# A vision tower's delta rule stage: two triangular inverses are placed by VectorE and ScalarE instead of by way of DRAM

## The chip, the cores and the metric

The kernel runs on the 8 cores of one Trainium2 chip. Each core has four images of the batch of 32 and all of the weights; the cores exchange nothing. The time is that of the slowest core, in microseconds (us). Each core has five engines with a queue each: TensorE (PE, whose weight loads the profile lists apart as PEld), VectorE (DVE), ScalarE (ACT), GpSimd (POOL) and SyncE (SP), which issues the DMAs. An engine works through its queue in order; semaphores order the engines against each other.

## The reference, cut to what matters

The tower makes an edge image, then runs a first attention and a small feed-forward layer, then a second attention with a delta rule and a mixture of eight experts. The change lies in the delta rule:

```python
def step(S, inp):
    q_t, k_t, v_t, b_t = inp
    v_new = (v_t - einsum('bhd,bhdm->bhm', k_t, S)) * b_t[..., None]
    S = S + einsum('bhd,bhm->bhdm', k_t, v_new)
    o_t = einsum('bhd,bhdm->bhm', q_t, S)
    return (S, o_t)
```

for 256 tokens and 16 heads of 16 channels per image. The kernel takes the tokens in chunks of 32. Within a chunk the recurrence is a triangular system, so that for each image, head and chunk a 32x32 unit triangular matrix has to be inverted: 128 of them per image. The inverses are then applied to the weighted keys (W) and to the values (V).

## The kernel before

The program has three stages: the front (edges, first attention, projections), the delta rule (`delta_rule`), and the back (the experts). The delta rule stage has its order written out by hand, one list for each engine; nothing is scheduled by a tool.

**Inverting.** The 128 matrices of an image lie one to a partition, a "lane". `multiply` and `subtract` do 31 steps of substitution. Image 0 is done by DVE alone, in PSUM (`p_pair`); image 1 by POOL, in SBUF (`d_lane_y1`); images 2 and 3 together by DVE (slots 31 to 61 of `substitute`), in PSUM (`p_ab`).

**Placing.** PE needs the inverses as 32x32 blocks of wide matrices (`inv[0]` = `d_inverse_wide`, `inv[1]` = the tile `head_then_expert_weights0`), zero outside the blocks. For images 0 and 1 the lanes go by DRAM: for image 0 ACT first copies PSUM to SBUF (`y_out`), SP stores the lanes (`store`) to the scratch `scr_lanes_y` and fetches them back in another order with four DMAs (`place`). For images 2 and 3, DVE transposes 32x32 squares (`turn_lanes`) and ACT copies the blocks with four copies of 32 partitions each (`blocks`).

**Applying.** On PE, W (`apply(n, 0, part)`) fills `p_pair`; ACT copies the even heads out (w, `applied_w`), DVE adds the odd ones (`w_ready`); then PE does V in the same banks, ACT v (`applied_v`), DVE `v_ready`; then PE turns V over (T) and ACT copies it (t).

**The scores.** Meanwhile PE makes 32 masked score blocks, eight per image (`scores(n, i)`, m = 8n + i, two matmul records each on line 1860), in two PSUM banks by turns, of which ACT copies each out (`qk_out`, line 1739) and POOL masks it. Before the scores of an image's half ACT spreads q over heads in eight copies (`q_one_head(n, c)`, line 1732). The tables `FIRST_PE`, `FIRST_ACT` and `FIRST_DVE` say behind which score, copy or substitution slot each step of applying images 0 and 1 stands. `clear_second` zeroes `inv[1]` (line 1760).

The join is in `update` for the first chunk, the first step of the recurrence over chunks: `if p == 0: pe.wait_ge(s_qk, NB * GROUPS)`, that is, all 32 copies. On line 1927 it begins with a matmul with zeros. All that follows (the recurrence, images 2 and 3, the back) stands behind it on PE.

Of the kernel before, what the change touches and what calls it, by code (L numbers as in the profile page):

```python
# [22 lines left out]
CH = 32  # L23
# [1337 lines left out]
def delta_rule(nc, NB, shared, banks, path, lead, wide, wo_h2, loads):  # L1361
# [10 lines left out]
    Y_IN, Y_OUT = {2: 1, 3: 2}, {0: 3}  # L1372
    CLEARED = 4
    assert QUADS * MB == P and CT * HB == H and GROUPS % CT == 0
    lanes_y = nc.dram_tensor("scr_lanes_y", (NB, QUADS, MB, CH, CH), f32, kind="Internal").ap()
    with ExitStack() as ctx:
# [27 lines left out]
        stored_from = [lane_k[0], lane_y[1]]  # L1404
        lanes_turned = {n: last_two[:, n - 2, :, :] for n in (2, 3)}
# [31 lines left out]
        s_yst = sem("d_lane_y_stored")  # L1437
        s_iw = sem("d_inverse_wide_loaded")
# [90 lines left out]
        def _(sp):  # L1529
# [7 lines left out]
            def store(n):  # L1537

                if n == ON_POOL:
                    sp.wait_ge(s_inv[n], 2 * STEPS)  # L1540
                else:
                    sp.wait_ge(s_y, Y_OUT[n])
                sp.dma_start(lanes_y[n].rearrange("i m s t -> (i m) s t"), stored_from[n][:, :, :]
                             ).then_inc(s_yst, 16)

            def place(n):

                sp.wait_ge(s_yst, 16 * (n + 1))
                if n == 0:
                    sp.wait_ge(s_eye, 5)  # L1550
                else:
                    sp.wait_ge(s_y, CLEARED)
                for c in range(QUADS):
                    rows = slice(c * CH, (c + 1) * CH)
                    sp.dma_start(inv[n % 2][rows, :, rows], lanes_y[n, c].rearrange("m s t -> s m t")
                                 ).then_inc(s_iw, 16)

# [58 lines left out]
        def _(dve):  # L1616
# [80 lines left out]
            def normed(n):  # L1697
# [27 lines left out]
        def _(sc):  # L1725
# [121 lines left out]
        def _(pe):  # L1847
# [15 lines left out]
            def apply(n, i, part):  # L1863


                if part == 0:
                    if i == 0:
                        if n < 2:
                            pe.wait_ge(s_iw, 16 * QUADS * (n + 1))
                        else:  # L1870
                            pe.wait_ge(s_block, QUADS * (n - 1))
                        if n == 1:
                            pe.wait_ge(s_v, 1)
                        elif n == 2:
                            pe.wait_ge(s_yT, 2)
# [508 lines left out]
```

## Time and profile before

| what | value |
|---|---|
| runs, median (lowest to highest) | 608.07 us (606.51 to 608.43) |
| profiled execution, its own time | 608.07 us |
| its span on the slowest core | 606.3 us |
| spans of the eight cores | 598.0 to 606.3 us |
| busy: PE, DVE, ACT, POOL | 526.2, 350.6, 215.1, 167.2 us |

The span goes from the first to the last instruction of the slowest core; the time is the device's. In a timeline a row gives the start, the duration, the line, the tiles written and read, how many instructions are merged in the row, and in brackets how long the engine had been idle and what released it.

### The profile page before, as it was taken

The page shows a single profiled execution, that of the slowest core. Times are in us where ns is not written, and L with a number is a line of the kernel's source. Part 1 is how long each engine was busy: PE and PEld are TensorE (multiplying, and loading weights), DVE is VectorE, ACT ScalarE, POOL GpSimd, SP SyncE. Part 2 cuts the span into 40 slices and gives each one's busy share as a digit, 9 for nine tenths or more (in the row PEclk, how much of TensorE's full clock was granted, in tenths as well). Part 3 has the DMA queues.
Part 4 walks back from the last instruction along what each step waited for, and adds up shares of the span by engine and source line. Part 5 has one row for each costly group of instructions (what it writes and reads, how often), then busy time and mean ns, then how long its engine had stood idle before and what let it go on. Part 6 is the DMA issues. An engine that isn't in the chain of part 4 may idle for free. (4 is left out here: it accounts for less than half of the span.)

```text
span 606.3 us, 9105 instructions; the slowest of 8 cores (598.0 to 606.3 us)
## 1 busy us (share of the span) xinstructions
PE 526.2 (87%) x3658; PEld 389.3 (64%) x3658; DVE 350.6 (58%) x774; ACT 215.1 (35%) x359; POOL 167.2 (28%) x195
## 2 busy tenths in 40 slices
PE   9999988989987987877777588897976999999997
PEld 7776655656655755655553154386765788888885
DVE  6253576854898277748899986464364233343422
ACT  0025324411622241243595867560022222222221
POOL 0200100308042601505278899900000120201100
PEclk9998899989999869987957678899899699999999
DMA  5602001000000000000054522003600000000000
GB/s 147 175 1 54 1 1 54 1 1 18 2 1 18 1 0 2 18 1 17 36 104 106 99 68 47 0 2 89 191 1 2 18 18 18 17 18 1 5 15 17
DMA packets 43835, 21.00 MB, mean 35 GB/s; under 512 B 30591, under 2 KB 42385, under 8 KB 43793
## 3 DMA queue, kind: packets, MB, share of 16 engines
q1 hardware_dynamic: 43572, 20.36, 13.1%
q8 instruction: 29, 0.48, 0.3%
q10 hardware_dynamic: 221, 0.06, 0.1%
q14 instruction: 13, 0.11, 0.1%
HBM read 15.17 MB, written 5.24 MB: 34 GB/s over the span
## 5 line engine op out<-in xcount | busy, mean ns | idle before, releaser
L2280 PE MATMUL m_pH<-lanes_then_lead_in,head_then_expert_weights 128*128 128x256 f32 x256 | 62.9, 390 | 0.0
L54 POOL TENSOR_TENSOR idle_pool<-idle_pool 1x1 f32<-1x1 f32 x14 | 4.8, 342 | 204.5 <-DVE ln_mv L784 202.9
L2289 PE MATMUL m_pY<-head_then_expert_weights,m_hid 128*128 128x256 f32 x256 | 60.3, 379 | 0.0
L2184 DVE SCALAR_TENSOR_TENSOR m_acc<-m_pY,m_gate,m_acc 128x256 f32<-128x256 f32 x56 | 24.5, 480 | 59.7 <-PE m_pY L2289 59.7
L2225 ACT ACTIVATE m_hid<-m_pH,m_bi 128x256 f32<-128x256 f32 x64 | 26.8, 470 | 82.9 <-PE m_pH L2280 82.9
L2280 PEld LDWEIGHTS m_pH<-lanes_then_lead_in,head_then_expert_weights 128*128 128x128 f32 x256 | 48.8, 195 | 7.7 <-issue 1.3
L2289 PEld LDWEIGHTS m_pY<-head_then_expert_weights,m_hid 128*128 128x128 f32 x256 | 48.4, 190 | 6.5
L818 DVE TENSOR_TENSOR att<-p_ab,causal 128x768 f32<-128x768 f32 x32 | 30.5, 952 | 31.3 <-PE p_ab L1200 31.1
L1594 POOL TENSOR_TENSOR d_qk_causal<-d_qk_causal,causal 128x512 f32<-128x512 f32 x32 | 39.3, 1261 | 0.0
L1200 PE MATMUL p_ab<-feats 64*128 64x256 f32 (+1 forms) x256 | 31.1, 363 | 7.1 <-DVE att L818 7.1
L1200 PEld LDWEIGHTS p_ab<-feats 64*128 64x128 f32 x256 | 23.1, 195 | 18.9 <-DVE att L818 9.4
L54 POOL TENSOR_TENSOR m_idle_pool<-m_idle_pool 1x1 f32<-1x1 f32 x4 | 0.7, 183 | 115.4 <-DVE m_mv L382 115.4
L1040 ACT ACTIVATE fsq<-p_ab,sqscale 128x1024 f32<-128x1024 f32 x16 | 17.8, 1115 | 35.2 <-PE p_ab L1181 35.2
L1135 PE MATMUL p_c<-idle_pe 128*128 128x256 f32 x120 | 30.2, 393 | 0.0
L1860 PE MATMUL p_d<-head_then_expert_weights,qkv_of_images 128*128 128x512 f32 x32 | 22.2, 783 | 6.3 <-ACT d_qk_causal L1739 6.0
L1860 PE MATMUL p_c<-head_then_expert_weights,qkv_of_images 128*128 128x512 f32 x32 | 22.1, 779 | 5.3 <-ACT d_qk_causal L1739 5.3
L1732 ACT ACTIVATE head_then_expert_weights<-qkv_of_images,head_sum 128x256 f32<-128x256 f32 x64 | 26.3, 496 | 0.0
L1135 PE MATMUL p_ab<-idle_pe 128*128 128x256 f32 x96 | 26.3, 437 | 0.0
L1334 PE MATMUL p_pair<-xT,w 128*128 128x256 f32 x96 | 24.6, 409 | 0.9 <-ACT xT L1101 0.7
L1135 PEld LDWEIGHTS p_ab<-idle_pe 128*128 128x128 f32 x96 | 20.9, 222 | 5.8 <-issue 2.4
L1135 PEld LDWEIGHTS p_c<-idle_pe 128*128 128x128 f32 x120 | 21.5, 189 | 4.2
L902 DVE SCALAR_TENSOR_TENSOR yc<-raw,cwh,yc 128x256 f32<-128x256 f32 x54 | 24.1, 515 | 0.0
(290 smaller groups left out, 1073.8 us busy)
## 6 DMA issues: line engine op xcount, KB each, us to landing
head_then_expert_weights<-in_w_in SPq DMA_DIRECT2D x1, 2048.0 KB, 12.2
head_then_expert_weights<-in_w_dn SPq DMA_DIRECT2D x1, 2048.0 KB, 17.7
xin<-in_x SPq DMA_DIRECT2D x12, 132.0 KB
xin<-in_x SPq DMA_DIRECT2D x24, 65.0 KB
scr_lanes_k<-d_kk_of_chunks SPq DMA_DIRECT2D x3, 512.0 KB, 3.6
scr_h<-h SPq DMA_DIRECT2D x4, 256.0 KB, 2.2
lanes_then_lead_in<-scr_lanes_k SPq DMA_DIRECT2D x8, 128.0 KB, 3.9
d_squares<-scr_lanes_k SPq DMA_DIRECT2D x8, 128.0 KB, 3.7
```

Of the source, the lines that this page charges most:

```text
L818: nc.vector.tensor_tensor(att[:, w % 2, :, :], psc[:, :, 0:T + P], causal[:, :].unsqueeze(1).to_broadcast([P, 2, T + P]), ALU.mult).then_i ...
L902: last = nc.vector.scalar_tensor_tensor(yc[:, o, :], raw[:, o, k:k + T], cwh[:, o, k:k + 1], yc[:, o, :], ALU.mult, ALU.add)
L1135: mm(dst, idle_pe[:, T:T + P], idle_pe[:, 0:T], start=True, stop=True)
L1200: last = mm(psc[:, i, cols], feats[rows, 1, PAIR_OF[w], keys], feats[rows, 0, PAIR_OF[w], queries], start=True, stop=True)
L1334: last = mm(pf[:, r % 2, o * T:(o + 1) * T], w1[:, k, (2 * r + o) * P:(2 * r + o + 1) * P], xT3[:, k, :], start=(k == 0), stop=(k == CT - 1))
L1594: TT(heads, heads, causal[:, 0:P].unsqueeze(1).to_broadcast([P, GH, P]), ALU.mult).then_inc(s_mq, 1)
L1732: last = A(q_head[:, c, h, :], q[n][:, c, :], ACT.Copy, scale=head_sum[:, h:h + 1])
L1860: mm(bank_of(m)[:, :], k[n][:, c, half], q_head[:, c, h:h + GH, half], start=True, stop=True).then_inc(s_g, 1)
L2184: last = nc.vector.scalar_tensor_tensor(acc[:, t, :], pY[e % 2][:, t, :], gate[parity][:, t, e:e + 1], (acc if e else h3[parity])[:, t, :] ...
L2225: last = A(hid[:, e % 2, c, :], pH[e % 2][:, c, :], ACT.Gelu_apprx_tanh, bias=bi[:, e, c:c + 1])
L2280: last = mm(pH[e % 2][:, f, :], wi[:, e, c, f * P:(f + 1) * P], xT[parity][:, c, :], start=(c == 0), stop=(c == CT - 1))
L2289: last = mm(pY[e % 2][:, t, :], hid[:, e % 2, c, t * P:(t + 1) * P], wd[:, e, c, :], start=(c == 0), stop=(c == CT - 1))
```

## The change

For images 0 and 1 too, DVE now turns the lanes (`turn_lanes`) and ACT copies the blocks (`blocks`). `y_out`, `store`, `place`, their semaphores and the scratch in DRAM are gone. DVE turns image 0 behind substitution slot 30 (the last of image 0) and image 1 behind slot 47. ACT copies image 0's blocks behind `qk_out(7)`, where `y_out(0)` stood, and image 1's behind `qk_out(19)`. The tables move: W, V and T of image 0 two scores forward, those of image 1 one score back; on DVE w and v of image 0 two slots forward.

```diff
-        FIRST_PE = {11: ("W", 0), 13: ("V", 0), 16: ("T", 0), 19: ("W", 1), 21: ("V", 1), 25: ("T", 1)}
...
-        FIRST_DVE = {43: ("w", 0), 46: ("v", 0), 51: ("w", 1), 54: ("v", 1)}
+        FIRST_PE = {9: ("W", 0), 11: ("V", 0), 14: ("T", 0), 20: ("W", 1), 22: ("V", 1), 26: ("T", 1)}
...
+        FIRST_DVE = {41: ("w", 0), 44: ("v", 0), 51: ("w", 1), 54: ("v", 1)}
...
-            for n in range(2):
-                store(n)
-                place(n)
...
             def turn_lanes(n):
-                if n == 2:
-                    dve.wait_ge(s_inv[TOGETHER], 2 * STEPS)
-                nc.vector.transpose(lanes_turned[n].rearrange("p m t -> p t m"), lane_y[TOGETHER][:, n - 2, :, :].rearrange(
-                    "p s t -> p t s")).then_inc(s_yT, 1)
+                if n <= TOGETHER:
+                    dve.wait_ge(s_inv[n], 2 * STEPS)
+                lanes = lane_y[n] if n < TOGETHER else lane_y[TOGETHER][:, n - TOGETHER, :, :]
+                nc.vector.transpose(lanes_turned[n].rearrange("p m t -> p t m"), lanes.rearrange("p s t -> p t s")
+                                    ).then_inc(s_yT, 1)
...
+            between.update({STEPS - 1: (turn_lanes, 0), STEPS + 16: (turn_lanes, 1)})
...
             def blocks(n):
-                sc.wait_ge(s_yT, n - 1)
-                sc.wait_ge(s_wvp, 2 * (n - 1))
+                sc.wait_ge(s_yT, n + 1)
+                if n == 0:
+                    sc.wait_ge(s_eye, 5)
+                elif n == 1:
+                    sc.wait_ge(s_y, CLEARED)
+                else:
+                    sc.wait_ge(s_wvp, 2 * (n - 1))
                 for i in range(QUADS):
                     rows = slice(i * CH, (i + 1) * CH)
                     A(inv[n % 2][rows, :, rows], lanes_turned[n][rows, :, :], ACT.Copy).then_inc(s_block, 1)
...
                 if m == GROUPS - 1:
-                    y_out(0)
+                    blocks(0)
+                if m == 2 * GROUPS + 3:
+                    blocks(1)
...
                     if i == 0:
-                        if n < 2:
-                            pe.wait_ge(s_iw, 16 * QUADS * (n + 1))
-                        else:
-                            pe.wait_ge(s_block, QUADS * (n - 1))
+                        pe.wait_ge(s_block, QUADS * (n + 1))
```

What the queues look like at three places. ACT first, from behind `qk_out(7)` to v0; `d_qk_causal` are the score copies, `p_pair,parity` the w and v steps, `causal` is `clear_second`. Before:

```order
L1756 ACTIVATE lanes_then_lead_in0<-p_pair 128x1024
L1732 ACTIVATE ne_head_then_expert_weights1<-qkv_of_images,head_sum 128x256 x8
L1739 ACTIVATE d_qk_causal1<-p_d 128x512
L1739 ACTIVATE d_qk_causal1<-p_c 128x512
L1760 ACTIVATE ne_head_then_expert_weights0<-causal 128x4096
L1739 ACTIVATE d_qk_causal1<-p_d 128x512
L1739 ACTIVATE d_qk_causal1<-p_c 128x512
L1768 ACTIVATE qkv_of_images<-p_pair,parity 128x512
L1739 ACTIVATE d_qk_causal1<-p_d 128x512
L1732 ACTIVATE ne_head_then_expert_weights1<-qkv_of_images,head_sum 128x256 x8
L1739 ACTIVATE d_qk_causal1<-p_c 128x512
L1768 ACTIVATE d_kk_of_chunks<-p_pair,parity 128x512
```
And with the change (line numbers are lower by up to 26):

```order
L1731 ACTIVATE d_inverse_wide<-lanes_then_lead_in0 32x32x32 x4
L1706 ACTIVATE ne_head_then_expert_weights1<-qkv_of_images,head_sum 128x256 x8
L1713 ACTIVATE d_qk_causal1<-p_d 128x512
L1713 ACTIVATE d_qk_causal1<-p_c 128x512
L1735 ACTIVATE ne_head_then_expert_weights0<-causal 128x4096
L1743 ACTIVATE qkv_of_images<-p_pair,parity 128x512
L1713 ACTIVATE d_qk_causal1<-p_d 128x512
L1713 ACTIVATE d_qk_causal1<-p_c 128x512
L1743 ACTIVATE d_kk_of_chunks<-p_pair,parity 128x512
```
The copy out of `p_pair` has become four block copies, and w0 and v0 stand ahead of `qk_out(10)` and of `q_one_head(2,0)`, where they stood behind.

ACT again, around the applying of image 1, from `qk_out(18)` to `q_one_head(3,1)`. Before:

```order
L1739 ACTIVATE d_qk_causal2<-p_d 128x512
L1739 ACTIVATE d_qk_causal2<-p_c 128x512
L1768 ACTIVATE qkv_of_images<-p_pair,parity 128x512
L1739 ACTIVATE d_qk_causal2<-p_d 128x512
L1732 ACTIVATE ne_head_then_expert_weights1<-qkv_of_images,head_sum 128x256 x8
L1739 ACTIVATE d_qk_causal2<-p_c 128x512
L1768 ACTIVATE d_kk_of_chunks<-p_pair,parity 128x512
L1739 ACTIVATE d_qk_causal2<-p_d 128x512
L1739 ACTIVATE d_qk_causal2<-p_c 128x512
L1732 ACTIVATE ne_head_then_expert_weights1<-qkv_of_images,head_sum 128x256 x8
```
And with the change:

```order
L1713 ACTIVATE d_qk_causal2<-p_d 128x512
L1713 ACTIVATE d_qk_causal2<-p_c 128x512
L1731 ACTIVATE ne_head_then_expert_weights0<-lanes_then_lead_in1 32x32x32 x4
L1713 ACTIVATE d_qk_causal2<-p_d 128x512
L1706 ACTIVATE ne_head_then_expert_weights1<-qkv_of_images,head_sum 128x256 x8
L1743 ACTIVATE qkv_of_images<-p_pair,parity 128x512
L1713 ACTIVATE d_qk_causal2<-p_c 128x512
L1713 ACTIVATE d_qk_causal2<-p_d 128x512
L1743 ACTIVATE d_kk_of_chunks<-p_pair,parity 128x512
L1713 ACTIVATE d_qk_causal2<-p_c 128x512
L1706 ACTIVATE ne_head_then_expert_weights1<-qkv_of_images,head_sum 128x256 x8
```
Four block copies stand behind `qk_out(19)`, and w1 and v1 one score copy later than before.

PE, from score 9 to V of image 0 and T; `g_ak_and_bv0` rows are W and V. Before:

```order
L1860 MATMUL p_c<-ne_head_then_expert_weights1,qkv_of_images 128x512
L1860 MATMUL p_d<-ne_head_then_expert_weights1,qkv_of_images 128x512
L1860 MATMUL p_c<-ne_head_then_expert_weights1,qkv_of_images 128x512
L1888 MATMUL p_pair<-d_inverse_wide,g_ak_and_bv0 32x128 x32
L1860 MATMUL p_d<-ne_head_then_expert_weights1,qkv_of_images 128x512
L1860 MATMUL p_c<-ne_head_then_expert_weights1,qkv_of_images 128x512
L1888 MATMUL p_pair<-d_inverse_wide,g_ak_and_bv0 32x128 x32
L1860 MATMUL p_d<-ne_head_then_expert_weights1,qkv_of_images 128x512
L1860 MATMUL p_c<-ne_head_then_expert_weights1,qkv_of_images 128x512
```
And with the change:

```order
L1837 MATMUL p_c<-ne_head_then_expert_weights1,qkv_of_images 128x512
L1862 MATMUL p_pair<-d_inverse_wide,g_ak_and_bv0 32x128 x32
L1837 MATMUL p_d<-ne_head_then_expert_weights1,qkv_of_images 128x512
L1837 MATMUL p_c<-ne_head_then_expert_weights1,qkv_of_images 128x512
L1862 MATMUL p_pair<-d_inverse_wide,g_ak_and_bv0 32x128 x32
L1837 MATMUL p_d<-ne_head_then_expert_weights1,qkv_of_images 128x512
L1837 MATMUL p_c<-ne_head_then_expert_weights1,qkv_of_images 128x512
L1837 MATMUL p_d<-ne_head_then_expert_weights1,qkv_of_images 128x512
L1876 MATMUL p_pair<-ident,d_kk_of_chunks 128x128 x4
```
W has moved ahead of scores 10 and 11, V ahead of scores 12 and 13.

## Rows read from the trace of the kernel before

**Rows 1.** The cores: span, and the granted clock of TensorE as a mean.
```profile
core 3: 606.3 us, clock 0.915
```

**Rows 2.** The chain that ended last, in order of time: start, us, what.
```profile
471.38 0.28 issue
```

**Rows 3.** Busy time of each engine between 332 and 390.6 us, core 3.
```profile
332.00:390.60 58.60, 44.15 (x318) 20.25 (x316) 43.06 (x91) 43.83 (x86) 55.62 (x68) 0.80 0.28 56
```

**Rows 4.** Timeline of ACT: start, us, engine, line, operation, count, idle time before.
```profile
340.62 1.02 ACT L1756 ACTIVATE lanes_then_lead_in<-p_pair 128x1024 f32<-128x1024 f32 x1
341.53 3.29 ACT L1732 ACTIVATE head_then_expert_weights<-qkv_of_images,head_sum 128x256 f32<-128x256 f32 x8
...
345.67 3.62 ACT L1760 ACTIVATE head_then_expert_weights<-causal 128x4096 f32<-128x4096 f32 x1
...
354.46 0.69 ACT L1768 ACTIVATE qkv_of_images<-p_pair,parity 128x512 f32<-128x512 f32 x1 [4.20 <-PE p_pair L1888]
...
356.90 3.29 ACT L1732 ACTIVATE head_then_expert_weights<-qkv_of_images,head_sum 128x256 f32<-128x256 f32 x8
```

**Rows 5.** Timeline of PE, same columns, core 3.
```profile
350.70 3.67 PE L1888 MATMUL p_pair<-d_inverse_wide,g_ak_and_bv 128*32 128x128 f32 x64 [2.33 <-DMA d_inverse_wide<-scr_lanes_y]
...
357.24 2.03 PE L1888 MATMUL p_pair<-d_inverse_wide,g_ak_and_bv 128*32 128x128 f32 x64
...
369.53 2.26 PE L1888 MATMUL p_pair<-head_then_expert_weights,g_ak_and_bv 128*32 128x128 f32 x64
...
382.68 1.12 PE L1860 MATMUL p_d<-head_then_expert_weights,qkv_of_images 128*128 128x512 f32 x2 [1.94 <-ACT d_qk_causal L1739]
...
385.28 1.91 PE L1860 MATMUL p_d<-head_then_expert_weights,qkv_of_images 128*128 128x512 f32 x2
386.99 1.09 PE L1860 MATMUL p_c<-head_then_expert_weights,qkv_of_images 128*128 128x512 f32 x2
...
388.84 1.05 PE L1860 MATMUL p_c<-head_then_expert_weights,qkv_of_images 128*128 128x512 f32 x2
390.67 1.09 PE L1927 MATMUL p_d<-d_inverse_wide,g_k_tok 32*128 32x512 f32 x2 [0.78 <-ACT d_qk_causal L1739]
```

**Rows 6.** Timeline of SyncE's DMA queue, issues.
```profile
341.67 0.35 SPq L1543 DMA_DIRECT2D scr_lanes_y<-lanes_then_lead_in  x1
344.73 2.86 SPq L1555 DMA_DIRECT2D d_inverse_wide<-scr_lanes_y  x4
...
360.37 2.48 SPq L1555 DMA_DIRECT2D head_then_expert_weights<-scr_lanes_y  x4
```

**Rows 7.** Timeline of DVE.
```profile
340.24 0.20 DVE L1526 TENSOR_TENSOR p_pair<-p_pair,d_lane_products 128x31 f32<-128x31 f32 x1
...
355.18 0.75 DVE L1633 SCALAR_TENSOR_TENSOR qkv_of_images<-p_pair,parity,qkv_of_images 128x512 f32<-128x512 f32 x1 [0.74 <-ACT qkv_of_images L1768]
...
392.69 0.69 DVE L1661 TENSOR_TENSOR d_state<-p_d,same_head 128x512 f32<-128x512 f32 x1 [8.41 <-PE p_d L1931]
393.30 1.95 DVE L1628 STREAM_TRANSPOSE d_squares<-p_ab 128x1024 f32<-128x1024 f32 x1
```

**Rows 8.** Timeline of ACT, later.
```profile
373.38 3.29 ACT L1732 ACTIVATE head_then_expert_weights<-qkv_of_images,head_sum 128x256 f32<-128x256 f32 x8
...
378.86 3.29 ACT L1732 ACTIVATE head_then_expert_weights<-qkv_of_images,head_sum 128x256 f32<-128x256 f32 x8
...
389.93 0.60 ACT L1739 ACTIVATE d_qk_causal<-p_c 128x512 f32<-128x512 f32 x1 [0.29 <-PE p_c L1860]
395.29 4.29 ACT L1752 ACTIVATE d_inverse_wide<-d_squares 32x1024 f32<-32x1024 f32 x4 [4.76 <-DVE d_squares L1628]
```

**Rows 9.** Timeline of POOL, the masks behind its substitution.
```profile
355.63 39.34 POOL L1594 TENSOR_TENSOR d_qk_causal<-d_qk_causal,causal 128x512 f32<-128x512 f32 x32
```

**Rows 10.** Timeline of PE on core 1.
```profile
347.53 2.02 PE L1888 MATMUL p_pair<-d_inverse_wide,g_ak_and_bv 128*32 128x128 f32 x64 [1.54 <-DMA d_inverse_wide<-scr_lanes_y]
...
382.35 1.09 PE L1927 MATMUL p_d<-d_inverse_wide,g_k_tok 32*128 32x512 f32 x2 [0.78 <-ACT d_qk_causal L1739]
```

More of the change, by code:

```diff
@@ L1371, in delta_rule @@
     TOGETHER = 2
-    Y_IN, Y_OUT = {2: 1, 3: 2}, {0: 3}
-    CLEARED = 4
+    Y_IN = {2: 1, 3: 2}
+    CLEARED = 3
     assert QUADS * MB == P and CT * HB == H and GROUPS % CT == 0
-    lanes_y = nc.dram_tensor("scr_lanes_y", (NB, QUADS, MB, CH, CH), f32, kind="Internal").ap()
     with ExitStack() as ctx:
@@ L1403, in delta_rule @@
         in_psum = {0: flat(banks["pair"][:, :, :]), 2: flat(banks["a"]), 3: flat(banks["b"])}
-        stored_from = [lane_k[0], lane_y[1]]
-        lanes_turned = {n: last_two[:, n - 2, :, :] for n in (2, 3)}
+        lanes_turned = spread_to
         lane_p = [sb("d_lane_products0", [P, 2 * (CH * CH // 4 + CH)]), sb("d_lane_products1", [P, CH * CH // 4 + CH])]
@@ L1436, in delta_rule @@
         s_inv = [sem(f"d_substitution_step{i}") for i in range(TOGETHER + 1)]
-        s_yst = sem("d_lane_y_stored")
-        s_iw = sem("d_inverse_wide_loaded")
         s_yT = sem("d_lane_y_turned")
@@ L1465, in place_of @@
             return c, a, g * GH
-        FIRST_PE = {11: ("W", 0), 13: ("V", 0), 16: ("T", 0), 19: ("W", 1), 21: ("V", 1), 25: ("T", 1)}
-        FIRST_ACT = {11: ("w", 0), 13: ("v", 0), 16: ("t", 0), 19: ("w", 1), 21: ("v", 1), 25: ("t", 1)}
-        FIRST_DVE = {43: ("w", 0), 46: ("v", 0), 51: ("w", 1), 54: ("v", 1)}
+        FIRST_PE = {9: ("W", 0), 11: ("V", 0), 14: ("T", 0), 20: ("W", 1), 22: ("V", 1), 26: ("T", 1)}
+        FIRST_ACT = {9: ("w", 0), 11: ("v", 0), 14: ("t", 0), 20: ("w", 1), 22: ("v", 1), 26: ("t", 1)}
+        FIRST_DVE = {41: ("w", 0), 44: ("v", 0), 51: ("w", 1), 54: ("v", 1)}
         BESIDE = ("L2 b2 y3,L3 b3 y3,y3,W20 W21,W22 W23,V20 V21 w2,V22 V23,W30 v2 W31,T2 W32,t2 W33,V30 w3 V31,V32 V33,v3 T3,t3",
@@ L1535, in spread @@
                                  ).then_inc(s_lk[n], 16)
-            def store(n):
-                if n == ON_POOL:
-                    sp.wait_ge(s_inv[n], 2 * STEPS)
-                else:
[L1542 to L1556, printed above, removed]
             def fetch(tile, src, done):
@@ L1752, in blocks @@
                     A(inv[n % 2][rows, :, rows], lanes_turned[n][rows, :, :], ACT.Copy).then_inc(s_block, 1)
-            def y_out(n):
-                sc.wait_ge(s_inv[n], 2 * STEPS)
-                A(stored_from[n].rearrange("p s t -> p (s t)"), in_psum[n], ACT.Copy).then_inc(s_y, 1)
             def clear_second():
@@ L1867, in apply @@
                     if i == 0:
-                        if n < 2:
-                            pe.wait_ge(s_iw, 16 * QUADS * (n + 1))
-                        else:
-                            pe.wait_ge(s_block, QUADS * (n - 1))
+                        pe.wait_ge(s_block, QUADS * (n + 1))
                         if n == 1:
@@ L1874, in apply @@
                         elif n == 2:
-                            pe.wait_ge(s_yT, 2)
+                            pe.wait_ge(s_yT, 4)
                         elif n == 3:
@@ L1898, in turn_v @@
                 if n == 2:
-                    pe.wait_ge(s_yT, 1)
+                    pe.wait_ge(s_yT, 3)
                 for c in range(CT):
```

## The prediction, made before the changed kernel ran

> **What bounds the kernel now.** The profiled execution took 608.07 us, the median of the three runs; the slowest core is core 3 with a span of 606.3 [rows 1], so 1.8 us lie outside the span and I carry them along. The chain that ended last is read first: its first piece stands at 471.38 [rows 2], in the last stage, where TensorE (PE) follows upon itself. Whatever is late when the delta rule stage hands over is late at the end, one for one. The change touches only that stage, between 332 and 391 us, so the second view is its busy time by engine [rows 3]: in 58.6 us PE is busy 44.2, VectorE (DVE) 43.1, ScalarE (ACT) 43.8, GpSimd (POOL) 55.6. No engine is full; the stretch is set by order and waits, and these are read from the timelines of ACT and PE.
>
> There the 32 scores run: PE makes score m, ACT copies it out (`qk_out(m)`), and since two banks take turns, score m waits for `qk_out(m-2)`. ACT also has `q_one_head` (8 copies, 3.29 us) at two places per image, and the steps of applying an inverse: W on PE, w on ACT, `w_ready` on DVE, V on PE (the same banks as W), v on ACT. All of it stands in one order per engine. For image 0 ACT waits 4.20 us for W0 [rows 4], and PE waits 2.33 us for W0's data from DRAM [rows 5]. The path of that data: ACT copies lanes from PSUM (ends 341.64) [rows 4], SyncE stores them at 341.67, fetches them back from 344.73 on [rows 6], and W0 starts at 350.70. Image 1's fetch is issued at 360.37 [rows 6], while W1 starts only at 369.53 behind scores [rows 5]: that transfer is hidden. The stage's join is the update at 390.67, which waits for the last `qk_out` (389.93 + 0.60) [rows 5, 8]. DVE finished its substitutions long before: it sat idle 8.41 us ahead of the first new state [rows 7].
>
> **The change, part by part.**
>
> *Removed.* `y_out(0)` on ACT: 1.02 as recorded, 0.91 from start to start, since the next record begins 0.11 before its end [rows 4]. Ten DMAs of SyncE; behind them on its queue stand two small fetches that nothing in this stage waits for: nothing.
>
> *DVE gets two turns.* The same shape is there for images 2 and 3: 1.95 us [rows 7]. Turn 0 follows the last substitution of image 0, which ends at 340.44 [rows 7], so it ends at about 342.4. This source is PSUM as in the known row. Turn 1 reads SBUF, for which there is no row; below, half the known time (1.0), above, one POOL mask more (39.34/32 = 1.23 [rows 9]), 3.2. It costs nothing either way: POOL's substitution, which it needs, is over at 355.6 [rows 9], the turn comes at about 365 to 367, and the copies it feeds at about 371 (below), so 4 us cover it. The DVE work behind both turns has the cover of the 8.41 us; 3.9 of it are spent.
>
> *ACT gets two groups of four block copies,* each 32x1024 as in image 2's group: 4.29 us a group [rows 8]. Its sources and targets differ only by tile; POOL and DVE now work beside it, but `q_one_head` takes 3.29 at 341.53 with both busy and 3.29 at 378.86 [rows 4, 8], so I see no surcharge. I take 4.29; as the low end 1.0, one copy's time, if the four overlapped, and as the high end 5.
>
> *PE moves W0 ahead of scores 10 and 11, V0 ahead of 12 and 13, and W1 and V1 one score back.*
>
> The sum is a replay of the three queues with these durations. A score at full clock costs PE 0.93 (two scores from 386.99 to 388.84), W or V 2.03, `w_ready` 0.75 [rows 5, 7]; an ACT record hands over 0.11 before its end. ACT is unchanged until 340.62. Then:
>
> - It waits 1.8 for turn 0 and copies blocks from 342.46 to 346.77. W0 can start at 346.8, 3.9 earlier than before.
> - But `q_one_head(1,1)` now starts at 346.8 instead of 341.53 (+5.2), and behind it come `qk_out(8)`, `qk_out(9)` and the 3.51 of `clear_second`. ACT reaches w0 at 354.43, where it was at 354.46: the 4.20 us of idle are used up, the early W0 is worth nothing to ACT, and `qk_out(10)` and `qk_out(11)`, which were done by then, still stand behind w0.
> - DVE makes w ready by 355.9; V0 starts at 355.97, 1.3 earlier than before. ACT moves `qk_out(10)` and `qk_out(11)`, waits 2.1 for V0, does v0 at 358.05 and `qk_out(12)` at 359.1, and starts `q_one_head(2,0)` at 359.55, not 356.90: **+2.65**.
> - `qk_out(19)` comes at 370.94; the blocks of image 1 take 371.4 to 375.7, `q_one_head(3,0)` starts at 376.2 instead of 373.38: **+2.8**. W1 runs beside it, but w1 stands behind it on ACT (379.40), V1 behind w1 on PE (380.94), v1 behind V1 on ACT (383.02): `q_one_head(3,1)` starts at 384.52 instead of 378.86, **+5.7**.
> - Scores 26 to 31 follow: `qk_out(31)` ends at 395.2, the update starts at 395.25 instead of 390.67, **+4.6**. That these last two differ is the clock: the replay had all its new part at full clock, the row did not.
>
> The clock is the other term. In this execution PE waited 2.33 ahead of W0 and ran it in 3.67 instead of 2.03; late scores took 1.91 instead of 1.09 [rows 5], a granted clock of 1.2 instead of 2.4 GHz. The same replay of the kernel before, with the half clock where the rows have it, ends at 390.71 against 390.67 in the trace; with full clock after score 6 it would end at 385.9. So this core lost 4.8 there. Core 1, at full clock in W0, needed 34.82 from W0 to the update [rows 10], core 3 39.97 [rows 5], a difference of 5.15: the size is right. In the replay of the change PE waits more often: 3.8 ahead of W0, 2.6 ahead of V0, 2.1 ahead of score 15, 2.7 ahead of score 18, 4.1 ahead of W1, 2.7 ahead of score 26. A half clock in W0 or W1 hides behind ACT's queue; in V0 it costs 1.7, in scores 18 and 19 1.5, in 27 and 28 1.6, in V1 1.7. I take V0 and the two pairs of scores: 4.8, as much as before. **Sum: 4.6 + 4.8 = +9.4**, or 617.5 us.
>
> The Trainium skill ("TensorE: Matmul & The Clock Gate", section "HAM oscillation — how this bites in real kernels") says that a TensorE which waits between bursts is throttled again and starts each next burst cold. That speaks against this change, and what it would make of it is the third rival.
>
> **The rivals.**
>
> *The early W0 carries through (faster).* If all behind W0 came with it, the gain would be 350.70 - 346.8 = 3.9 us: 604.2. For it: PE and ACT did wait for W0, and a store and a fetch in series are gone. Against it: the lane of ACT above, where blocks and `q_one_head(1,1)` eat the whole of it by w0. It decides once a group of blocks costs ACT less than some 1.5 us: with that price the full clock replay ends at the old 390.7, and below it the change is faster on this core if the clock holds. The row has 4.29. The Trainium skill ("DMA: Bandwidth & Descriptors", the fixed and variable cost components) gives each DMA about 2.0 us of fixed cost, so the two in series would by it be worth an estimated 4 us. The trace has 3.06 from store to fetch and 5.97 from fetch to W0 [rows 5, 6], more than that.
>
> *ACT swallows it (no change).* ACT is idle 58.6 - 43.8 = 14.8 us of the stretch [rows 3], and what is added is 2 x 4.29 - 0.91 + 1.8 of waiting = 9.5. Were the idle time free to use, the time would be 608. Against it: it is idle because it waits for scores whose banks it must itself empty, and only the 4.20 are a wait that the change removes.
>
> *Every new wait costs the clock.* With a half clock after each of the six waits the replay ends near 403, +12.5: 620.6. For it: the half clock of the late scores followed a wait of only 1.94 [rows 5]. Against it: on core 1, W0 ran in 2.02 after a wait of 1.54 [rows 10].
>
> **How the numbers follow.** Forecast, +4.6 to +11 (the clock kinder or as harsh as before): 0.70. Every wait costs, +11 to +14: 0.18. ACT swallows it, within 0.3% (1.8 us, about what a measurement can tell from no change): 0.06. W0 carries through, faster by more than 0.3%: 0.06. Predicted 617.5; the range goes from 611.5 (a group of blocks at 3 us and a full clock, +2 to +4.6, with some room) to 622 (the third rival and 1.5 for other cores' luck). Slower by over 0.3%: 0.88, same 0.06, faster 0.06.
>
> **What would show it.** Right: W0 starts 3 to 4 us earlier against the last row before it; ACT has no idle time ahead of w0, or little; the four block copies of L1731 take 4.3; `q_one_head(1,1)` starts 5 us later; DVE sits idle some 7 us ahead of the w of image 1; the update starts 5 to 12 us later; the last stage keeps its length. Wrong: block copies that overlap, an update at 391 or earlier, ACT idle for microseconds ahead of w0, or a last stage of another length.

## The result, and the profile after

The changed kernel took 620.1 us in the median of four runs (619.2 to 621.02), the kernel before 608.25 (606.51 to 610.37) on the same chip: a ratio of 1.0194, with a 95% interval of 1.0167 to 1.0221. It is slower by about 2%. In some executions a pair of cores or a whole die ran at a lower clock and took longer: these cores are not read, the times below leave such executions out, and so do the ratios but for a few on the second chip, which are therefore the weaker evidence. The profiled execution took 619.2 us, 11.1 more than that of the kernel before, and its span on the slowest core, core 3 again, is 617.4 against 606.3 [rows 1].

The timeline of PE on core 3 comes first (columns as in [rows 5]). It begins with score 7; the rows of line 1862 are W0, V0, W1 and V1, those of line 1837 scores.

```profile
338.07 2.08 PE L1837 MATMUL p_c<-head_then_expert_weights,qkv_of_images 128*128 128x512 f32 x2 [4.43 <-ACT d_qk_causal L1713]
...
346.81 3.31 PE L1862 MATMUL p_pair<-d_inverse_wide,g_ak_and_bv 128*32 128x128 f32 x64 [3.57 <-ACT d_inverse_wide L1731]
...
355.97 3.28 PE L1862 MATMUL p_pair<-d_inverse_wide,g_ak_and_bv 128*32 128x128 f32 x64 [3.36 <-DVE qkv_of_images L1606]
...
364.98 1.13 PE L1837 MATMUL p_c<-head_then_expert_weights,qkv_of_images 128*128 128x512 f32 x2 [2.10 <-ACT d_qk_causal L1713]
...
370.46 2.07 PE L1837 MATMUL p_d<-head_then_expert_weights,qkv_of_images 128*128 128x512 f32 x2 [2.54 <-ACT d_qk_causal L1713]
372.33 1.62 PE L1837 MATMUL p_c<-head_then_expert_weights,qkv_of_images 128*128 128x512 f32 x2
...
378.80 3.67 PE L1862 MATMUL p_pair<-head_then_expert_weights,g_ak_and_bv 128*32 128x128 f32 x64 [4.00 <-ACT head_then_expert_weights L1731]
382.40 1.78 PE L1837 MATMUL p_c<-head_then_expert_weights,qkv_of_images 128*128 128x512 f32 x2
384.02 1.02 PE L1837 MATMUL p_d<-head_then_expert_weights,qkv_of_images 128*128 128x512 f32 x2
384.97 2.03 PE L1862 MATMUL p_pair<-head_then_expert_weights,g_ak_and_bv 128*32 128x128 f32 x64
...
392.40 1.13 PE L1837 MATMUL p_d<-head_then_expert_weights,qkv_of_images 128*128 128x512 f32 x2 [2.54 <-ACT d_qk_causal L1713]
...
393.80 1.02 PE L1837 MATMUL p_c<-head_then_expert_weights,qkv_of_images 128*128 128x512 f32 x2
394.66 1.02 PE L1837 MATMUL p_d<-head_then_expert_weights,qkv_of_images 128*128 128x512 f32 x2
...
399.23 1.09 PE L1901 MATMUL p_d<-d_inverse_wide,g_k_tok 32*128 32x512 f32 x2 [0.78 <-ACT d_qk_causal L1713]
400.16 1.29 PE L1905 MATMUL p_d<-qkv_of_images,g_k_tok 32*128 32x128 f32 x8
401.38 2.93 PE L1981 MATMUL p_pair<-causal,ident 128*128 128x256 f32 x6
...
405.23 1.56 PE L1981 MATMUL p_pair<-causal,ident 128*128 128x256 f32 x6
```

W0 starts at 346.81 where it started at 350.70 [rows 5]; score 7 stands within 0.05 us of its place before, so the two axes can be laid on each other. The 3.9 us are there, and 1.3 of them are left at the next step: V0 starts at 355.97 against 357.24. Then W1 comes at 378.80 against 369.53, and the update at 399.23 against 390.67, **8.56 us later**. PE now waits for ACT or DVE ahead of W0, V0, score 15 (364.98), score 18 (370.46), W1 and score 26 (392.40). ACT's timeline tells why:

```profile
342.47 4.29 ACT L1731 ACTIVATE d_inverse_wide<-lanes_then_lead_in 32x1024 f32<-32x1024 f32 x4 [1.69 <-DVE lanes_then_lead_in L1601]
346.79 3.30 ACT L1706 ACTIVATE head_then_expert_weights<-qkv_of_images,head_sum 128x256 f32<-128x256 f32 x8
...
350.95 3.61 ACT L1735 ACTIVATE head_then_expert_weights<-causal 128x4096 f32<-128x4096 f32 x1
354.46 0.67 ACT L1743 ACTIVATE qkv_of_images<-p_pair,parity 128x512 f32<-128x512 f32 x1
...
359.31 0.69 ACT L1743 ACTIVATE d_kk_of_chunks<-p_pair,parity 128x512 f32<-128x512 f32 x1 [3.22 <-PE p_pair L1862]
...
361.16 3.29 ACT L1706 ACTIVATE head_then_expert_weights<-qkv_of_images,head_sum 128x256 f32<-128x256 f32 x8
...
374.48 4.27 ACT L1731 ACTIVATE head_then_expert_weights<-lanes_then_lead_in 32x1024 f32<-32x1024 f32 x4
...
379.40 3.30 ACT L1706 ACTIVATE head_then_expert_weights<-qkv_of_images,head_sum 128x256 f32<-128x256 f32 x8
382.61 0.67 ACT L1743 ACTIVATE qkv_of_images<-p_pair,parity 128x512 f32<-128x512 f32 x1
...
387.04 0.69 ACT L1743 ACTIVATE d_kk_of_chunks<-p_pair,parity 128x512 f32<-128x512 f32 x1 [1.37 <-PE p_pair L1862]
...
388.58 3.28 ACT L1706 ACTIVATE head_then_expert_weights<-qkv_of_images,head_sum 128x256 f32<-128x256 f32 x8
```

There is no bracket ahead of w0 (354.46): the 4.20 us of [rows 4] have been filled by the block copies (342.47) and by `q_one_head(1,1)`, which starts at 346.79 instead of 341.53. From there ACT is late by 4.26 (`q_one_head(2,0)`), 6.02 (`q_one_head(3,0)`) and 9.72 us (`q_one_head(3,1)`, 388.58 against 378.86) [rows 4, 8]. DVE, in the same stretch, has time:

```profile
340.48 1.96 DVE L1601 STREAM_TRANSPOSE lanes_then_lead_in<-p_pair 128x1024 f32<-128x1024 f32 x1
...
355.16 0.75 DVE L1606 SCALAR_TENSOR_TENSOR qkv_of_images<-p_pair,parity,qkv_of_images 128x512 f32<-128x512 f32 x1 [1.92 <-ACT qkv_of_images L1743]
...
364.93 2.16 DVE L1601 STREAM_TRANSPOSE lanes_then_lead_in<-d_lane_y 128x1024 f32<-128x1024 f32 x1
...
383.31 0.75 DVE L1606 SCALAR_TENSOR_TENSOR qkv_of_images<-p_pair,parity,qkv_of_images 128x512 f32<-128x512 f32 x1 [10.78 <-ACT qkv_of_images L1743]
...
401.49 0.69 DVE L1634 TENSOR_TENSOR d_state<-p_d,same_head 128x512 f32<-128x512 f32 x1 [7.21 <-PE p_d L1905]
```

The turns cost 1.96 and, from SBUF, 2.16 us; DVE sits idle 10.78 us ahead of the w of image 1 and still 7.21 ahead of the first new state. The chain that ended last begins 10.11 us later than in [rows 2] and then stays on PE in the last stage:

```profile
481.49 0.19 issue
481.68 1.84 PE m_pG L2230 x8
483.53 3.19 PE m_pH L2254 x8
```

The hand-over is 10 us late, and the last stage of 135 us adds 1.1 more. Since what follows the update varies by some microseconds from core to core in every kernel, the experiments below are read mainly by the stretch from score 7 to the update on each core. On cores 0 to 7 it was 49.4, 47.2, 50.9, 52.7, 52.4, 49.5, 49.3 and 50.9 us before (median 50.2), and 59.5, 59.5, 61.1, 61.2, 59.4, 59.6, 59.8 and 62.9 with the change (median 59.7): 9.5 more.

### The profile page after: what moved, and what is told of

Same layout as the page of the kernel before. It is cut to its first block and busy times, and to the rows that moved or that the text cites. A ratio compares the mean times of both kernels' runs of the same rounds, so it can differ in the third digit from the quotient of the medians.

```text
span 617.4 us, 9104 instructions; the slowest of 8 cores (605.2 to 617.4 us)
## 1 busy us (share of the span) xinstructions
PE 528.1 (86%) x3658; PEld 393.2 (64%) x3658; DVE 354.2 (57%) x776; ACT 222.8 (36%) x366; POOL 167.3 (27%) x195
## 5 line engine op out<-in xcount | busy, mean ns | idle before, releaser
L2263 PE MATMUL m_pY<-head_then_expert_weights,m_hid 128*128 128x256 f32 x256 | 61.6, 385 | 0.0
L2254 PEld LDWEIGHTS m_pH<-lanes_then_lead_in,head_then_expert_weights 128*128 128x128 f32 x256 | 49.5, 198 | 7.9 <-issue 1.3
L2263 PEld LDWEIGHTS m_pY<-head_then_expert_weights,m_hid 128*128 128x128 f32 x256 | 49.3, 194 | 6.8
L1135 PE MATMUL p_c<-idle_pe 128*128 128x256 f32 x120 | 30.2, 393 | 0.0
L1837 PE MATMUL p_d<-head_then_expert_weights,qkv_of_images 128*128 128x512 f32 x32 | 20.5, 726 | 5.8 <-ACT d_qk_causal L1713 5.6
```

The lines of the kernel that those rows point to most:

```text
L1135: mm(dst, idle_pe[:, T:T + P], idle_pe[:, 0:T], start=True, stop=True)
L1837: mm(bank_of(m)[:, :], k[n][:, c, half], q_head[:, c, h:h + GH, half], start=True, stop=True).then_inc(s_g, 1)
L2254: last = mm(pH[e % 2][:, f, :], wi[:, e, c, f * P:(f + 1) * P], xT[parity][:, c, :], start=(c == 0), stop=(c == CT - 1))
L2263: last = mm(pY[e % 2][:, t, :], hid[:, e % 2, c, t * P:(t + 1) * P], wd[:, e, c, :], start=(c == 0), stop=(c == CT - 1))
```

## The experiments

The theory: the block copies and the new order load ACT, which is what the scores wait for, and each wait of PE costs a part of the clock on top. Rivals: the tables alone did it; the clock alone did it; the way by DRAM was worth something of its own.

**Which half of the change costs: old tables, or the way by DRAM.** First the change with the three tables of the kernel before:

```diff
-        FIRST_PE = {9: ("W", 0), 11: ("V", 0), 14: ("T", 0), 20: ("W", 1), 22: ("V", 1), 26: ("T", 1)}
+        FIRST_PE = {11: ("W", 0), 13: ("V", 0), 16: ("T", 0), 19: ("W", 1), 21: ("V", 1), 25: ("T", 1)}
```

> The change with FIRST_PE, FIRST_ACT and FIRST_DVE of the kernel before, so that only the copies and turns are new. Theory (block copies on ScalarE's queue cost, the tables cost too): the replay of the queues puts the update 6.4 us later than before at full clock and 8.6 with the half clock that its waits bring, so 614.5 to 617. Rival (only the new tables cost, the copies are covered by ScalarE's idle time): 608, as before. Rival (only the copies cost): 620, as the change.

It took 614.24 to 616.54 us, a ratio of 1.0129 (1.0062 to 1.0196); score 7 to the update took 58.7 to 62.1 us, median 58.8. So 8.6 of the 9.5 us are there without the new tables, as the theory had it. Then the reverse, the kernel before with DRAM and the tables of the change:

```diff
-        FIRST_PE = {11: ("W", 0), 13: ("V", 0), 16: ("T", 0), 19: ("W", 1), 21: ("V", 1), 25: ("T", 1)}
+        FIRST_PE = {9: ("W", 0), 11: ("V", 0), 14: ("T", 0), 20: ("W", 1), 22: ("V", 1), 26: ("T", 1)}
```

> The kernel before with the tables of the change: all inverses still go by DRAM and the copy out of PSUM stays. Theory: PE must hold scores 10 and 11 behind W0, which still waits for DRAM, and V follows W after two scores; the replay puts the update 3.9 us later at full clock, 5.6 with the half clock: 612 to 614. Rival (only the copies cost): 608. Rival (only the tables cost): 620.

It took 612.79 to 615.6 us, 1.0108 (1.0052 to 1.0165), and 56.2 to 57.7 us from score 7 to the update, 7.3 more than before in the median where 5.6 were expected. PE timelines on core 3, first the W0 of this kernel, then the W1 of the one with the old tables:

```profile
347.71 3.49 PE L1888 MATMUL p_pair<-d_inverse_wide,g_ak_and_bv 128*32 128x128 f32 x64 [9.23 <-DMA d_inverse_wide<-scr_lanes_y]
```

```profile
367.18 3.67 PE L1862 MATMUL p_pair<-head_then_expert_weights,g_ak_and_bv 128*32 128x128 f32 x64 [4.86 <-ACT head_then_expert_weights L1731]
```

With the tables moved and the data still coming by DRAM, PE stands 9.23 us ahead of W0; with the copies on ACT and the tables not moved, 4.86 us ahead of W1, for ACT's blocks. Either half alone costs most of what both cost together (8.6 and 7.3 against 9.5): they don't add. The likely reason is that both make the same lane late, that of PE and ACT waiting on each other; no run shows that by itself.

**Half of the copies.** Only two of the four block copies of images 0 and 1 are made, so half of these two images' inverses are left out.

```diff
-                for i in range(QUADS):
+                for i in range(QUADS if n >= TOGETHER else QUADS // 2):
```

> The change with two of the four block copies of images 0 and 1 each; the blocks of the other two quarters of their inverses stay unwritten, so that half of these two images' inverses is left out. Theory (ScalarE's queue sets the end): 2 x 2.15 us less on ScalarE ahead of the update give the replay 3.9 us at full clock, 4.4 with the half clock, so 615.5 to 616.5 against the 620 of the change. Rival (the loss is VectorE's turns, or the half clock alone): 619 to 620, no change by half the copies.

613.22 us, 1.0116 (1.0042 to 1.0191), a little lower than expected. The median from score 7 to the update is 55.8 us: 3.9 less for 4.3 us less of copies. ACT's load is paid for nearly one for one. The eight cores fall in two groups, 53.2 to 53.5 where V0 ran in 2.02 us and 55.7 to 57.0 where it took 3.3 to 3.66. From V0's start to the update it is 37.2 us in the first, 38.6 to 38.8 on four cores of the second and 41.1 on the fifth: on the four the half clock in V0 costs about what it adds to V0, 1.3 to 1.6 us, and the rest of their difference was there before V0 began.

**A half clock in W0.** Six idle matmuls keep PE busy between the turn of image 0 and W0.

```diff
+                        if n == 0:
+                            pe.wait_ge(s_yT, 1)
+                            awake(6)
                         pe.wait_ge(s_block, QUADS * (n + 1))
```

> The change with six idle matmuls of 128x256 on PE ahead of W0, once VectorE has turned image 0 out of that bank, so that PE does not stand still there. Theory (a half clock in W0 hides behind ScalarE's queue): W0 takes 2.0 instead of 3.3 to 3.7, yet ScalarE reaches w0 at the same place in its queue, some 12 us behind the start of the block copies, and from score 7 to the update it is 59 to 62 us as in the change. Rival (the half clock in W0 is paid for): that stretch is 1.3 to 1.6 us shorter on each core.

The rows of W0, V0 and W1 on PE, core 0 (a second chip; six cores are read):

```profile
344.12 2.02 PE L1865 MATMUL p_pair<-d_inverse_wide,g_ak_and_bv 128*32 128x128 f32 x64 [1.46 <-ACT d_inverse_wide L1731]
...
353.28 3.56 PE L1865 MATMUL p_pair<-d_inverse_wide,g_ak_and_bv 128*32 128x128 f32 x64 [3.36 <-DVE qkv_of_images L1606]
...
374.57 3.67 PE L1865 MATMUL p_pair<-head_then_expert_weights,g_ak_and_bv 128*32 128x128 f32 x64 [3.84 <-ACT head_then_expert_weights L1731]
```

W0 runs at 2.4 GHz now (2.02 us; 3.3 to 3.67 in the change), yet V0 starts 9.16 us behind W0 (353.28 - 344.12), just as in the change, where W0 took 3.31 (355.97 - 346.81). So the half clock in W0 was hidden. The stretch from score 7 to the update, 60.2 to 61.2 us on these six cores, which had 59.4 to 62.9 in the change, can't show it alone, since the half clock wasn't removed: V0, which follows a wait of 3.36, has it instead (3.56; on five of the eight cores of the change V0 took 2.02).

**The order alone.** The kernel before, with DRAM, and W, V and T spaced three scores apart, so that one `q_one_head` or several score copies lie between a step of PE and its copy on ACT.

```diff
-        FIRST_PE = {11: ("W", 0), 13: ("V", 0), 16: ("T", 0), 19: ("W", 1), 21: ("V", 1), 25: ("T", 1)}
+        FIRST_PE = {13: ("W", 0), 16: ("V", 0), 19: ("T", 0), 22: ("W", 1), 25: ("V", 1), 29: ("T", 1)}
...
-        FIRST_DVE = {43: ("w", 0), 46: ("v", 0), 51: ("w", 1), 54: ("v", 1)}
+        FIRST_DVE = {43: ("w", 0), 46: ("v", 0), 52: ("w", 1), 56: ("v", 1)}
```

> The kernel before with three scores between W and V, V and T instead of two and three (W0 behind score 13, V0 16, T0 19, W1 22, V1 25, T1 29; on VectorE w and v in slots 43, 46, 52, 56). Theory (PE and ScalarE wait on each other in the round of W, w, V, v, and scores in between hide it): the replay ends at 380.9 at full clock instead of 385.9, and with fewer waits there is less half clock, 381.9 instead of 390.1: 600 to 603. Rival (the order between scores and the applying of the inverses is not what sets the stage): 608.

601.9 us (599.57 to 602.79), as the theory had it, and a ratio of 0.990 (0.9871 to 0.9929): it beats both kernels. PE on core 3:

```profile
354.26 2.02 PE L1888 MATMUL p_pair<-d_inverse_wide,g_ak_and_bv 128*32 128x128 f32 x64
...
359.51 2.02 PE L1888 MATMUL p_pair<-d_inverse_wide,g_ak_and_bv 128*32 128x128 f32 x64
...
368.04 2.02 PE L1888 MATMUL p_pair<-head_then_expert_weights,g_ak_and_bv 128*32 128x128 f32 x64
...
373.52 2.02 PE L1888 MATMUL p_pair<-head_then_expert_weights,g_ak_and_bv 128*32 128x128 f32 x64
...
382.93 1.09 PE L1927 MATMUL p_d<-d_inverse_wide,g_k_tok 32*128 32x512 f32 x2 [0.78 <-ACT d_qk_causal L1739]
```

No row of W or V has a bracket, and all run in 2.02 us. From score 7 (339.05) to the update it is 43.88 us here, 43.1 to 45.1 on all cores, 6.3 less than before in the median. W0 starts **later** than in both other kernels, 15.2 us behind score 7, against 12.7 before and 8.7 with the change. Run again on the second chip, beside the kernels further down:

> The kernel before with its tables spaced three scores apart, once more, on the same chip as the three others: 43 to 45.5 us from score 7 to the update, ratio 0.987 to 0.993.

0.9879 (0.9837 to 0.9922) and 43.0 to 45.3 us.

**The change in a spaced order.** The changed kernel, spaced alike but with W, V and T of image 0 one score earlier, and with image 1 turned two slots earlier; the blocks are copied by ACT as in the change.

```diff
-        FIRST_PE = {9: ("W", 0), 11: ("V", 0), 14: ("T", 0), 20: ("W", 1), 22: ("V", 1), 26: ("T", 1)}
+        FIRST_PE = {12: ("W", 0), 15: ("V", 0), 18: ("T", 0), 22: ("W", 1), 25: ("V", 1), 29: ("T", 1)}
...
-            between.update({STEPS - 1: (turn_lanes, 0), STEPS + 16: (turn_lanes, 1)})
+            between.update({STEPS - 1: (turn_lanes, 0), STEPS + 14: (turn_lanes, 1)})
```

> The change with the same tables as the run with the copies on VectorE, the copies still on ScalarE. Theory: the spacing takes some 7 us of the change's loss back, the copies' 8.6 us on ScalarE stay: the replay ends at 393.6 against 390 for the kernel before, 611 to 612.5. Rival (the change's loss is all in its tables): 602, as the kernel before with spaced tables. Rival (spacing does nothing for it): 620.

The ratio is 1.0107 (1.0027 to 1.0186), and score 7 to the update takes 55.7 to 57.2 us: 3.9 less than the change, but 12 more than the kernel before spaced. Some 7 us less than the change were expected, so the spacing gave back about half of that: PE waits 7.5 to 9.6 us ahead of score 10, whose bank ACT, busy with blocks and with `q_one_head` behind them, had not emptied. None of the three orders tried hides the copies on ACT.

**The copies on VectorE.** The same order, with each group of copies issued by DVE right behind its turn:

```diff
+                if n < TOGETHER:
+                    dve.wait_ge(s_yT, n + 1)
...
+                    for i in range(QUADS):
+                        rows = slice(i * CH, (i + 1) * CH)
+                        nc.vector.tensor_copy(inv[n][rows, :, rows], lanes_turned[n][rows, :, :]).then_inc(s_block, 1)
```

> The change with the block copies of images 0 and 1 on VectorE, right behind its turns, and three scores between W and V (W0 behind score 12, V0 15, T0 18, W1 22, V1 25, T1 29; VectorE's w and v in slots 41, 44, 49, 52, its turn of image 1 in slot 45). What a group of four copies takes on VectorE no run shows; between 2.4 us (about 0.6 a copy) and 4.4 (1.1 a copy, as on ScalarE). Theory (the copies hurt because ScalarE's queue is the one that the scores wait for; VectorE has idle time ahead of w): the replay ends at 383 to 388 with the half clock, against 390 for the kernel before and 401 for the change: 601 to 606. Rival (the round from PSUM to the wide matrices costs the same on any engine, or POOL and VectorE hold each other up): 611 or more, as the next run or worse.

This missed: 1.0146 (1.0057 to 1.0235). Six cores took 50.5 to 52.8 us from score 7 to the update, two took 65.1 and 66.9. On one of those two, core 1, DVE's copies, then POOL's masks:

```profile
345.18 3.82 DVE L1611 COPY d_inverse_wide<-lanes_then_lead_in 32x1024 f32<-32x1024 f32 x4
...
368.83 21.17 DVE L1611 COPY head_then_expert_weights<-lanes_then_lead_in 32x1024 f32<-32x1024 f32 x4
```

```profile
359.07 28.23 POOL L1566 TENSOR_TENSOR d_qk_causal<-d_qk_causal,causal 128x512 f32<-128x512 f32 x23
395.24 1.27 POOL L1566 TENSOR_TENSOR d_qk_causal<-d_qk_causal,causal 128x512 f32<-128x512 f32 x1 [7.94 <-ACT d_qk_causal L1722]
```

Image 0's four copies take 3.82 us while POOL substitutes. Image 1's take 21.17, and end (390.00) only after POOL has run out of masks (359.07 + 28.23 = 387.30). Core 3 is like it (20.95); on the other six cores they took 5.70 to 6.86. On core 0 they took 5.75, and POOL's 32 masks 41.21 instead of 39.34 [rows 9]. To test that the masks held them up, POOL's tenth mask was made to wait for the copies:

```diff
+                    if n * GROUPS + i == 9:
+                        pool.wait_ge(s_block, 2 * QUADS)
                     mask(n, i)
```

> As the kernel with the copies on VectorE, but POOL's ten-th mask waits until VectorE has copied the blocks of image 1, so that no mask runs beside these copies. If the masks were what held the copies up, the four copies of image 1 take 3.8 to 4.5 us on every core (they took 5.75 on one core and 21.17 on another), score 7 to the update takes 50 to 51.5 us on all eight cores, and the time is within 0.5% of the kernel before. Rival: something else held them up, and some cores still show about 65 us and copies of 15 us or more.

```profile
364.48 3.57 DVE L1613 COPY head_then_expert_weights<-lanes_then_lead_in 32x1024 f32<-32x1024 f32 x4
```

```profile
354.24 11.12 POOL L1566 TENSOR_TENSOR d_qk_causal<-d_qk_causal,causal 128x512 f32<-128x512 f32 x9
368.13 28.32 POOL L1566 TENSOR_TENSOR d_qk_causal<-d_qk_causal,causal 128x512 f32<-128x512 f32 x23 [2.78 <-DVE head_then_expert_weights L1613]
```

The copies of image 1 now take 3.57 to 4.54 us on all eight cores, and the stretch 47.9 to 49.6: the masks were the cause. The other executions agree: beside the masks, in two more of them, one core took 622.6 and 616.3 us, 18 and 11 above the next; with the masks held back none stood out so. (The stretch is 2 us shorter than expected; 1.2 of them are the copies on a core like core 0, 4.54 instead of 5.75.) The ratio, 1.0006 (0.984 to 1.0173), says only that the change done in this way is about even with the kernel before. It stays some 5 us behind the spaced kernel with DRAM (43.9): W1 now starts 32.1 to 34.0 us behind score 7, having waited 0.9 to 3.7 us for the copies of image 1, where it starts 28.2 to 30.2 us behind it there.

**Image 0 alone by VectorE**, image 1 by DRAM, so that no copy stands on ACT and none meets a mask; spaced order. On DVE and PE, against the kernel with both images on VectorE (SyncE has the store and the fetches of image 1 back, and v of image 1 stands one slot later on DVE):

```diff
-            between.update({STEPS - 1: (turn_lanes, 0), STEPS + 14: (turn_lanes, 1)})
+            between.update({STEPS - 1: (turn_lanes, 0)})
...
-                        pe.wait_ge(s_block, QUADS * (n + 1))
+                        if n == 1:
+                            pe.wait_ge(s_iw, 16 * QUADS)
+                        else:
+                            pe.wait_ge(s_block, QUADS * max(n, 1))
```

> Image 0 turned and copied to its place by VectorE alone, image 1 by way of DRAM as before, tables spaced three scores apart (12, 15, 18, 22, 25, 29). ACT copies no block, and no copy of VectorE meets the masks. Theory, ACT's load and the spacing decide, not the way by DRAM: score 7 to the update 43 to 45.5 us, ratio to the kernel before 0.987 to 0.993, the same as the spaced kernel with DRAM. Rival, the early inverse is worth something of its own: 40 to 42 us and a ratio under 0.986.

0.9927 (0.9903 to 0.9951). Seven cores took 43.8 to 44.3 us, core 3 47.8. No better than with DRAM (0.9879 beside it): in this order the early inverse, with its 5.8 us of turn and copies on DVE, is worth nothing. And the same with PE's and ACT's old tables:

```diff
-        FIRST_PE = {12: ("W", 0), 15: ("V", 0), 18: ("T", 0), 22: ("W", 1), 25: ("V", 1), 29: ("T", 1)}
+        FIRST_PE = {11: ("W", 0), 13: ("V", 0), 16: ("T", 0), 19: ("W", 1), 21: ("V", 1), 25: ("T", 1)}
```

> As the one before, but with PE's and ACT's tables of the kernel before, so that W of image 0 stands where it stood and only its data come early. No wait for DRAM ahead of W0 any more. If that wait was worth its length and a part of the half clock, score 7 to the update takes 46 to 49 us instead of about 50.2 and the ratio is 0.993 to 0.998; if the wait only moves to another place, 50 and 1.000.

A miss on both sides: 53.8 to 55.5 us on six cores, and 1.0157 (0.9863 to 1.0452), too wide to tell. On core 1, PE's rows of W0 and V0, and `w_ready` on DVE:

```profile
347.18 2.02 PE L1880 MATMUL p_pair<-d_inverse_wide,g_ak_and_bv 128*32 128x128 f32 x64
...
358.58 3.66 PE L1880 MATMUL p_pair<-d_inverse_wide,g_ak_and_bv 128*32 128x128 f32 x64 [7.46 <-DVE qkv_of_images L1625]
```

```profile
357.78 0.74 DVE L1625 SCALAR_TENSOR_TENSOR qkv_of_images<-p_pair,parity,qkv_of_images 128x512 f32<-128x512 f32 x1
```

W0 waits for nothing here, as expected. But DVE, with 5.8 us more ahead of its substitution slots, reaches `w_ready` only at 357.78, 7.8 us after the w of ACT (349.25 to 349.94) is there, and V0 pays 7.46 us of waiting and a half clock. I had moved `w_ready` two slots forward; it needed more. So what the wait for DRAM was worth in the old order stays open.

## Why the prediction was right, and which of its steps were off

The forecast was 617.5 us by way of ACT; the profiled execution took 619.2 and the median is 620.1. That is 11.85 above the kernel before: by the number alone it lies in the band of the third rival (+11 to +14, given 0.18) and nearer to its 620.6 than to the forecast. The rows tell the two apart: the update came 8.56 us later, near the 9.4 of the sum and not the 12.5 of the rival, and the rest arose behind the update, where neither had a term. Up to there the mechanism is the one predicted, but four terms of the sum are of a wrong size, and that they leave the total so near is in part luck, since one of them has the other sign.

- **Early W0, worth nothing to ACT.** Predicted 346.8, and w0 at 354.43 without idle time; measured 346.81 and 354.46. The rival in which W0 carries through falls.
- **The copies.** 4.29 and 4.27 us a group, as taken from image 2's; the low end of 1.0 is excluded.
- **The chain on ACT.** By the replay, with its own 3.2 us of half clock (V0, scores 18 and 19), `q_one_head(3,0)` would come at 376.2 + 3.2 = 379.4 and w1 at 379.40 + 3.2 = 382.6; they came at 379.40 and 382.61.
- **"A half clock in W0 or W1 hides behind ACT's queue."** True of W0 (V0 9.16 us behind it either way). Of W1 it missed by 0.9 us: W1 took 3.67, score 21 behind it 1.78, and V1 started at 384.97 although w was ready at 383.31 + 0.75 = 384.06. PE, not ACT, was last there.
- **Scores 27 and 28 at half clock, 1.6 us.** Wrong: after a wait of 2.54 ahead of score 26 they ran at full clock. With the 0.9 of W1 the clock cost 8.56 - 4.6 = 4.0 up to the update, where 4.8 stood. Of PE's six waits five came within 0.25 us of the replay; that ahead of V0 was 3.36 instead of 2.6.
- **Directly behind the update.** Not in the sum: the first idle matmuls there ran at the half clock (2.93 us at 401.38 for six that take 1.56 at full clock, as at 405.23): 1.4 of the 1.5 us by which the hand-over (the last stage's first matmul, 10.02 late) loses more than the update.
- **"The last stage keeps its length."** Off by 1.1 us: it began 10.0 later and ended 11.1 later. Its chain has stretches at half clock in both kernels (3.19 at 483.53 above); in which rows they fall differs, and no experiment was made on it. With these four the sum is 9.4 + 0.9 - 1.6 + 1.5 + 1.1 = 11.3, where 11.1 were measured.
- **DVE idle some 7 us ahead of w1.** 10.78, since w1 came 3.2 later than at full clock; DVE was no bound, and turn 1 (2.16) lay within its bounds.
- **The rivals.** No change: excluded. The third, a half clock after each of six waits (+12.5 up to the update), is too harsh: on core 3 W0, V0, score 18 and W1 had it, scores 15 and 26 did not, with 1.13 us after 2.10 and after 2.54 of waiting. Which waits cost differs by core: on core 0 V0 took 2.02 after a wait of 3.32, and the two scores behind score 15 took 1.87 and 1.91. In "TensorE: Matmul & The Clock Gate", section "HAM oscillation — how this bites in real kernels", the Trainium skill describes a kernel whose TensorE waits between its bursts and starts each next one cold. The trace of core 3 agrees in four of six places.

What none of my rivals held: that the time before was itself set by this order. I took the waits of the kernel before as given, and compared the change with them. Spacing alone is worth 6 us on the same engines.

## What to carry to other kernels

Before you shorten the way of one operand, ask which queue the work of the new way goes on; here 8.6 us of copies went on the one engine that emptied the banks for which TensorE waited, and half of them taken away gave 3.9 us back. When two engines hand work to and fro in one order, leave between a step and its answer as much other work as the answer takes: that made this kernel 1% faster with nothing else changed, and the wait for DRAM ahead of W0 was gone. And when VectorE copies within SBUF while GpSimd streams elementwise work, look at every core: it may cost some 2 us on six of them and some 15 on two.

## What the hardware showed that was not expected

**VectorE and GpSimd.** Four copies of 32x1024 in SBUF took 3.57 to 4.54 us with POOL held back from its tenth mask on; beside the masks 5.70 to 6.86 on six cores, and 21.17 and 20.95 on two. The row of 21.17 above, core 1, is made up of these two:

```profile
368.83 19.01 DVE L1611 COPY head_then_expert_weights<-lanes_then_lead_in 32x1024 f32<-32x1024 f32 x1
387.88 2.12 DVE L1611 COPY head_then_expert_weights<-lanes_then_lead_in 32x1024 f32<-32x1024 f32 x3
```

The first copy stood through fifteen masks; the three behind it took 0.7 each once POOL had run out of masks. POOL lost nothing on these two cores (23 masks in 28.23 and 28.25 us, 1.23 each, as in [rows 9]). On the six others three of the four copies took 1.64, and the masks grew longer too. "SBUF — State Buffer" of the Trainium skill, section "Who interferes with whom", says that such copies and GpSimd can want the same port pair, and that whoever has it blocks the other for a whole instruction. The six cores agree: an estimate from the page's rule and the rows, one mask and one copy, is at most 1.23 + 0.7 = 1.93 a copy. The 19.01 of the first copy on core 1 are about ten times that: VectorE was passed over again and again. Why on these two cores no run shows.

**The half clock falls in one burst or in the next.** In the run with the masks held back, W0 took 3.07 to 3.20 us and V0 2.02 on cores 0, 2 and 3, and W0 2.02 and V0 3.28 to 3.67 on cores 1, 6 and 7, where the stretch is 49.1 to 49.6 us instead of 47.9 to 48.1. VectorE was later on the second three: its first turn began 3.4 to 4.2 us behind score 7 instead of 2.3 to 2.8, and V0 waited 2.7 to 3.6 us for `w_ready` instead of 1.2 to 1.6. With image 0 on VectorE and the spaced order it was the same: the one core that had the half clock in V0 needed 47.8 instead of 43.8 to 44.3 us, its turn began 4.1 us behind score 7 instead of 2.4 to 2.8, and V0 started 1.1 to 1.7 us later. So the cost on these cores is VectorE's lateness and the half clock together; no run changed one alone.
